# A narrower wait for the late copy, rows kept one unit later, and four unread products in the tail of an attention and feed-forward kernel

### Which function is being tuned?

```python
def reference(x, ctx, Wq, Wk, Wv, Wo, bo, w1, b1, w2, b2, gamma, beta):
    xn = layernorm(x)                                   # (4, 256, 128)
    q, k, v = heads(xn @ Wq), heads(ctx @ Wk), heads(ctx @ Wv)
    attn = softmax(q @ k.T * 64 ** -0.5)                # per batch and head, 256 x 512
    x = x + merge(attn @ v) @ Wo + bo
    t = layernorm(x)
    # the router's weights are overwritten by a one for expert 0
    y = t + relu(t @ w1[0] + b1[0]) @ w2[0] + b2[0]
    return x + layernorm(y) * gamma + beta
```

### What does the change do?

1. TensorE waits for the second copy of the upper transposes (`hi_kept`, 2u + 2) ahead of the key projection only in units where ptr_hi is written next, and in the units of the second layer. In units of the transposed rows the wait stands just before those transposes.
2. In the fourth batch, the adding up of the third batch's second layer (`keep_y`) moves from the end of unit 29 into unit 30, behind the first two row maxima. Its statistics move to the end of unit 30.
3. VectorE takes the reciprocal of the second group of rows after the second copy of the upper transposes instead of before it.
4. In the tail TensorE multiplies ones by ones four times (256, 128, 128 and 128 columns) into a score bank that nothing reads afterwards: one product ahead of each of the two transposes of normalised rows, and one behind each.

```diff
--- before.py
+++ after.py
@@ -573,13 +573,15 @@
                     dve.wait_ge(tb2_made, fb * TT)
                 apply_norm(t_sb, x2, mv2, rs2, t, t_made)
 
-            def finish_y(fb):
+            def keep_y(fb):
                 dve.wait_ge(tb2_made, fb * TT + TT)
                 dve.wait_ge(y_done, fb + 1)
                 if fb > 0:
                     dve.wait_ge(y_centred, fb)
                 nc.vector.tensor_tensor(y_sb[:, :, :], y_bank(fb)[:, 0:NQ].rearrange("p (t d) -> p t d", t=TT),
                                         tb2[:, :, :], ALU.add).then_inc(y_made, 1)
+
+            def stats_of_y(fb):
                 dve.wait_ge(y_made, fb + 1)
                 for t in range(TT):
                     stats(st3, mv3, y_sb, t, ln3_stats, ln3_aggr, fb * TT + t)
@@ -615,6 +617,9 @@
                     row_max(u + 1, 1)
                 if u == 0:
                     keep_transposed(0, 1)
+
+                if u + 2 == UNITS:
+                    keep_y(LAST - 1)
                 if fb >= 0 and p == TT_SLOT:
                     norm2(fb, 0)
                     norm2(fb, 1)
@@ -626,10 +631,10 @@
                     keep_k_lo(2)
                 if more:
                     row_max(u + 1, 2)
-                    row_rden(u + 1, 1)
                 if u > 0:
                     keep_transposed(u, 1, ptr_hi if more else score_bank[3])
                 if more:
+                    row_rden(u + 1, 1)
                     row_max(u + 1, 3)
                     row_rden(u + 1, 2)
                 if u + 2 < UNITS:
@@ -644,8 +649,11 @@
                     stats1(g * TT, g * TT + TT)
                 if fb >= 0 and p in OUT_SLOTS:
                     residual(fb, p - OUT_SLOTS[0], ptr_hi)
-                if has_second_layer(u):
-                    finish_y(fb)
+                if has_second_layer(u) and fb < LAST - 1:
+                    keep_y(fb)
+                    stats_of_y(fb)
+                if u + 2 == UNITS:
+                    stats_of_y(LAST - 1)
 
             residual(LAST, 0, tail_wo_bank[0])
             norm2(LAST, 0)
@@ -864,7 +872,8 @@
                         pe.wait_ge(xT_lo_made, (u + 2) // PAIRS + 1)
                     project_q(u + 2, ptr_lo)
 
-                pe.wait_ge(hi_kept, 2 * u + 2)
+                if u < 2 or u in XT_SLOTS or fb >= 0 and (p in OUT_SLOTS or hidden_of(u) or has_second_layer(u)):
+                    pe.wait_ge(hi_kept, 2 * u + 2)
                 if u == 0:
                     value_piece(0, 0, 3, ptr_hi)
                 if u == 1:
@@ -947,9 +957,16 @@
             out_project(LAST, 1, tail_wo_bank[1], range(PAIRS - 1))
             pe.wait_ge(tail_attn, 2)
             out_project(LAST, 1, tail_wo_bank[1], (PAIRS - 1,))
-            for t in range(TT):
+
+            def keep_busy(w):
+
+                nc.tensor.matmul(score_bank[0][:, 0:w], ones[:, 0:P], ones[:, 0:w], start=True, stop=True)
+
+            for t in range(TT):
+                keep_busy((NQ, P)[t])
                 pe.wait_ge(t_made, LAST * TT + t + 1)
                 nc.tensor.transpose(tail_t_bank[t][:, 0:P], t_sb[:, t, :], ident[:, :]).then_inc(tT_done, 1)
+                keep_busy(P)
                 pe.wait_ge(tT_kept, LAST + t + 1)
                 tail_hidden(t)
             for t in range(TT):
```

### Where does the old version spend its time?

One profiled execution on the slowest core, in us unless ns is written; L12 is line 12 of the kernel. 1 busy time (PEld: TensorE's weight loads), 2 busy tenths in 40 slices (PEclk: granted clock), 3 DMA queues, 4 the chain that ended last, 5 costly groups with the idle time before them and its releaser, 6 DMA issues.

```text
span 262.5 us, 6451 instructions
## 1 busy us (share of the span) xinstructions
PE 250.0 (95%) x2474; PEld 184.4 (70%) x2474; DVE 188.0 (72%) x471; ACT 195.9 (75%) x483; POOL 176.7 (67%) x215
## 2 busy tenths in 40 slices
PE   7878999999999999999999999999999999998973
PEld 3456777777777767777777777777777786775863
DVE  1687778787787777667788767668877667677234
ACT  3788888888886868886887767896888657976320
POOL 1847888989767548787678448666588456864742
PEclk9999999999999999999999999999999999999987
DMA  6950000000000000000000000000000000000000
GB/s 173 262 168 0 2 2 0 2 2 1 2 0 2 1 4 0 2 0 2 2 0 22 0 4 1 2 0 2 2 0 24 0 2 1 2 0 4 18 5 20
DMA packets 5582, 4.87 MB, mean 19 GB/s; under 512 B 496, under 2 KB 4592, under 8 KB 5552
## 3 DMA queue, kind: packets, MB, share of 16 engines
q1 hardware_dynamic: 5440, 4.26, 6.2%
q10 hardware_dynamic: 112, 0.20, 0.4%
HBM read 3.93 MB, written 0.52 MB: 17 GB/s over the span
## 4 chain that ended last, share of the span: by engine, by line
PE 83%; DVE 9%; ACT 3%; DMA 2%; issue 1%; POOL 1%; POOLq 0%; DVEq 0%
PE pv_bank L760 19%; PE score_bank L730 16%; PE ptr_lo L747 11%; PE ptr_hi L766 5%; PE proj_bank L684 4%; PE ptr_lo L684 3%; DVE negmax L542 3%; PE proj_bank L686 3%; PE proj_bank L685 3%; PE pv_bank L684 2%; PE pv_bank L686 2%; PE pv_bank L685 2%; PE ptr_hi L781 2%; DMA x_sb<-in_x 2%; PE ptr_hi L789 2%
## 5 line engine op out<-in xcount | busy, mean ns | idle before, releaser
L256 POOL TENSOR_TENSOR probs<-probs,rden 128x512 f32<-128x512 f32 x125 | 127.7, 1040 | 62.4 <-DVE rden L547 58.5
L399 ACT ACTIVATE probs<-score_bank,negmax 128x512 f32<-128x512 f32 x128 | 87.9, 687 | 15.8 <-DVE negmax L542 14.1
L542 DVE TENSOR_REDUCE negmax<-score_bank 128x1 f32<-128x512 f32 x128 | 84.4, 681 | 1.0 <-PE score_bank L730 0.3
L557 DVE COPY probsT<-ptr_hi 128x512 f32<-128x512 f32 x63 | 42.9, 682 | 27.8 <-PE ptr_hi L747 27.3
L760 PE MATMUL pv_bank<-probsT,values 128*64 128x256 f32 x496 | 60.4, 385 | 0.0
L747 PEld LDWEIGHTS ptr_lo<-ident,probs 64*128 64x128 f32 x504 | 38.1, 138 | 18.0 <-issue 13.0
L747 PE MATMUL ptr_lo<-ident,probs 64*128 64x64 f32 x504 | 42.8, 225 | 2.2 <-DVE probs L552 1.0
L760 PEld LDWEIGHTS pv_bank<-probsT,values 128*64 128x64 f32 x496 | 32.8, 136 | 15.7
L747 PE MATMUL ptr_hi<-ident,probs 64*128 64x64 f32 x504 | 42.9, 225 | 0.0
L405 ACT ACTIVATE probsT<-ptr_lo 128x512 f32<-128x512 f32 x63 | 37.4, 593 | 3.3 <-PE ptr_lo L747 2.4
L747 PEld LDWEIGHTS ptr_hi<-ident,probs 64*128 64x128 f32 x504 | 38.1, 138 | 0.0
(11 more groups left out here) (157 smaller groups left out, 382.2 us busy)
## 6 DMA issues: line engine op xcount, KB each, us to landing
ctx_sb<-in_ctxT SPq DMA_DIRECT2D x1, 576.0 KB, 8.5
wq_sb<-in_Wq SPq DMA_DIRECT2D x2, 256.0 KB, 5.4
wo_sb<-in_Wo SPq DMA_DIRECT2D x1, 512.0 KB, 9.5
w_sb<-in_w SPq DMA_DIRECT2D x2, 256.0 KB, 7.5
wk_sb<-in_Wk SPq DMA_DIRECT2D x2, 192.0 KB, 5.4
wv_sb<-in_Wv SPq DMA_DIRECT2D x2, 192.0 KB, 5.6
x_sb<-in_x SPq DMA_DIRECT2D x1, 384.0 KB, 6.9
out<-out_sb SPq DMA_DIRECT2D x3, 128.0 KB, 2.3
```

Of the source, the lines that this page charges most:

```text
L256: nc.gpsimd.tensor_tensor(probs[:, u % 2, i, :], probs[:, u % 2, i, :], rden[:, u % 2, i:i + 1].to_broadcast([P, NK]), ALU.mult).then_inc( ...
L399: nc.scalar.activation(probs[:, u % 2, i, :], score_bank[i][:, :], ACT.Exp, bias=negmax[:, u % 2, i:i + 1], accum_out=den[:, u % 2, i:i + ...
L542: nc.vector.tensor_reduce(negmax[:, u % 2, i:i + 1], score_bank[i][:, :], AX_X, ALU.max, negate=True).then_inc(maxed, 1)
L557: nc.vector.tensor_copy(probsT[:, u % 2, :, :, cols(2 * qt + 1, DH)], src[:, :].rearrange("k (h t q) -> k h t q", h=2, t=KT)).then_inc(hi_ ...
```

### What were the times without the change?

| | |
|---|---|
| median of 3 runs | 263.31 us (263.28, 263.31, 264.36) |
| the profiled execution, its own time | 264.34 us |
| its span | 262.5 us |
| TensorE busy | 250.0 us, 95% of the span |
| VectorE, ScalarE, GpSimd busy | 188.0, 195.9, 176.7 us |
| the chain that ended last | PE 83%, DVE 9%, ACT 3%, DMA 2%, issue 1%, POOL 1% |

### What happened to the run time?

The edit saved 2.9% of the run time.

The changed kernel took 256.11 us (median of 4 runs, 256.03 to 256.11). The kernel before took 263.84 us beside it (median of 4 runs, 263.28 to 264.40). The ratio is 0.971, with a 95% interval of 0.968 to 0.974: 7.7 us faster, where 1.6 us had been forecast. The profiled execution took 256.11 us, with a span of 254.3 us.

A forecast was written before the change was run, and what follows sets the result against it. The prediction took TensorE as the bound in the middle, with the tail hanging on it. It summed 0.4 (narrowed wait) + 1.1 (last but one unit) + 0.1 (tail clock) = 1.6 us off 263.3, so 261.7 us, range 260.4 to 262.7.

The forecast's parts named there:

- The wait that the change narrows shows as 0.6 us in three places: Middle of the kernel: where the condition is false TensorE runs on into the key projection, winning back 0.3 to 0.5 us.
- TensorE stands almost without a gap, so only its own waits can be won: Middle of the kernel: TensorE was taken as the bound, with only its own waits to be won; no size of its own.
- The reciprocal was counted only as a risk: GpSimd and tail: later reciprocal and added products delay them by what the waits gave, low clock in more runs; 263.8 us.
- Unit 30, 1.1 us: Last but one unit: copy ahead of the rows closes 0.41 us, dropped wait before output projection 0.7 us; together 1.1 us.
- The kept rows, which were to be ready about 2 us earlier: Last but one unit: the output projection's other condition, met about 2 us earlier, as the keeping follows two row maxima.
- The normalisations of the last unit did start earlier, as forecast: GpSimd normalisations were to start earlier too, and so not take the gain back; no size given.
- The four products of ones, 0.1 us: Tail: they fill TensorE's gaps against the low clock; full clock up to 1.3 us, counted 0.1 us less any delay.
- That a median hardly holds this loss: Tail's low clock: two of three timed runs were a microsecond quicker, so the median may hardly contain the loss.

### Why was the prediction wrong?

The direction was right and the size was far off: 261.7 us forecast, within 260.4 to 262.7, and 256.11 us measured.

**The main cause.** TensorE waited in nearly every unit for the vector engine's second copy of the upper transposes. This copy ended about 0.03 us after TensorE was ready for the key projection (68.14 against 68.11 us in unit 7), and that cost 0.18 us: 0.08 us until the next product started, and 0.10 us because that product's weights were not loaded ahead. In 26 units the loss was 0.18 us on average, and in the three in which normalised rows are transposed 0.46 us. That makes the 6.0 us by which the stretch from the first to the last scores shrank (225.59 to 219.57 us). The moved reciprocal frees the 26, as the copy then ends 0.31 us earlier. Alone it took 4.69 us off this stretch. The narrower wait frees 8 of them and the three. Alone it took 2.88 us off. Where both act one is enough, so together they give 6.0 us and not 7.6 us. With everything changed but the reciprocal, the kernel took 258.90 us instead of 256.11.

The rest of the 7.7 us is smaller. At full clock the end became 1.4 us shorter, and the start gave 0.7 us back. The median of the kernel before, 263.84 us, lies midway between two runs at 263.3 and two at 264.4 us, so it holds about half a microsecond of a slower level. Some 0.5 us is left over, within the spread of single runs (262.79 to 263.84 us for the kernel before in runs without the low clock).

**"The wait that the change narrows shows as 0.6 us in three places", of which 0.3 to 0.5 us would come back: this step failed.** The list of waits counts a wait only where the engine is drawn idle. The end of a product is modelled: the last query product is drawn 0.28 us long, though behind an unhindered one the next product starts after 0.12 us. A gap of 0.08 us behind it lies under its drawn length, and the 0.10 us that follow are drawn as a first key product of 0.50 instead of 0.40 us. The three places listed were just the units in which the copy came later still (0.47 us from product to product, as the vector engine there normalises two tiles ahead of it). The page *Perfetto Trace Analysis* of the Trainium skill, section "Tensor Engine Instruction (MATMUL, LD_WEIGHTS)", says that the profiler estimates the end of a TensorE instruction instead of observing it. The trace agrees: products drawn 0.28 us long start 0.12 us apart.

**"TensorE stands almost without a gap, so only its own waits can be won": the conclusion was true, the reading of it was not.** TensorE was drawn busy 127.61 of 128.00 us in the middle (64 to 192 us of the trace before). From that it was taken that little was to be had beyond the listed waits. In the same stretch every ordinary unit held 0.2 us of waits that are not drawn.

**The reciprocal was counted only as a risk: this was the largest term, and it stood at nothing.** It was feared that the later reciprocal would delay GpSimd and with it the tail. It did delay GpSimd a little: the second normalisation of unit 7 starts 4.27 us behind the first product of its scores, and started 4.01 us behind it before. But no wait of TensorE for GpSimd appears in the list, and the stretch from the first to the last scores shrank by all that the late copy had cost. So the exchange on the vector engine was the largest single gain, the 4.69 us above. With it alone the kernel took 258.58 us (257.20 to 259.57) where the kernel before took 263.27.

**Unit 30, 1.1 us: right mechanism, slightly small.** The copy ahead of the added-up rows and the dropped wait ahead of the output projection were to close 0.41 and 0.7 us. At full clock, the stretch from the last scores to the end was 24.94 us with the old order (the kernel before with only the four products of ones added) and 23.55 us with the new one, so 1.4 us. With the rows alone put back into the changed kernel it was 24.19 us, and the gap of 0.4 us was back. With only the wait narrowed in the kernel before it was 24.12 us. The kept rows, which were to be ready about 2 us earlier, were ready 1.3 us before TensorE used their bank (233.35 against 234.69 us), which was enough. The normalisations of the last unit did start earlier, as forecast: the first came 2.76 us behind the last scores instead of 3.62 us.

**The four products of ones, 0.1 us: right in size, but they did not do the work.** Without them the changed kernel's tail took 23.54 us instead of 23.55 and kept its full clock. So in the changed kernel they are worth nothing that shows. The half clock of the profiled execution of before cost about 1.5 us (26.46 against 24.94 us). That a median hardly holds this loss was true of later runs and not of the first. Of the four runs beside the changed kernel two took 264.4 us, like that execution, so their median holds part of it. Of 16 later runs of the kernel before only three had a mean clock of 0.99, with times above 264 us. Added alone to the kernel before, the products gave a ratio of 0.997 (0.995 to 1.000). Whether they avert the low clock there is not shown: none of those 6 runs had it.

### What carries over to other kernels?

In an engine that looks busy throughout, measure from the start of one product to the start of the next and compare the same pair where nothing can hinder it; a wait met a few hundredths of a microsecond late can be missing from the list of waits, and here it cost 0.18 us on average in each of 26 units. Then look at which engine releases the wait, and put what it has to deliver ahead of small work that itself waits for a third engine. A wait that guards a bank only some units use belongs in those units, but if it is met early it costs nothing that these traces show.

### What did the runs show of the hardware?

A wait of TensorE whose releasing copy ended 0.03 us after TensorE was ready cost 0.18 us (unit 7 of the kernel before). The product started 0.05 us after the copy's end. In four units the copy ended up to 0.02 us before that moment, and the step to the next product was still 0.16 or 0.17 us instead of 0.12. With the copy 0.27 us ahead or more, the same wait stood in the stream and the step was 0.11 or 0.12 us, as in the units that have no wait at all. The larger part, 0.10 us, goes with the weight load of the next product. Where the wait was still open, the load started together with its product (both at 68.19 us). Where it was met early, the load started at 67.70 us and the product at 67.82. The page *TensorE: Matmul & The Clock Gate* of the Trainium skill, section "Step-by-step: what each phase is for", says that the engine pulls weight loads ahead of products in flight. The trace after shows this, with a lead of 0.12 us, and the trace before shows no lead where the wait was still open.

The opening products of ones took from 4.31 to 5.49 us in eight traces, each of another kernel but with the same code ahead of the loads, and the first scores started between 10.24 and 11.35 us. What differs is when TensorE comes to its full pace: from the second on, these products start about 0.86 us apart before that and 0.43 us apart after. In the three traces with 5.49 us all six are at the slower pace, in the one with 4.31 us the last two are at full pace. That moves the time of a profiled run by up to a microsecond, more than the kept rows (0.64 us) were worth. Such a part is seen in a stretch of the trace and not in a median of four.
